# Differential attention: diagonal masks by bf16 products on TensorE instead of triangles on GpSimd, rotary work in two jobs, and local queries padded to 128 rows

## The chip, the cores and the metric

The kernel runs on one core of a Trainium2 chip. The metric is the device time of one execution in microseconds (us). TensorE's clock has two levels here, 1.2 and 2.4 GHz; the profile gives the granted clock of a stretch as a share of 2.4 GHz.

## The reference

The reference is a chain of eight residual layers over x of shape (8, 512, 256): differential attention, an expert layer, attention with local windows and routed tokens, the expert layer again, a state space layer, a quantised feed-forward layer, full attention, and the feed-forward layer again. Two of them matter here, cut to what is computed:

```python
# differential attention: 8 heads of two 16-wide maps, causal
q, k = rotary(rmsnorm(x @ Wq)), rotary(rmsnorm(x @ Wk))      # (B, T, 16, 16)
att = softmax(mask(q @ k.T / sqrt(16)))                      # 16 maps a batch, causal
y = (att[map 1] - lam * att[map 2]) @ v                      # 8 heads, 32 wide
out = (layernorm(y) * (1 - LAMBDA_INIT)) @ Wproj

# attention with windows ("light") and routed tokens ("heavy"): 8 heads, 64 wide
sim   = q @ look_around(k).T * 64 ** -0.5      # windows of 64, one to each side
light = softmax(where(valid, sim, -max)) @ v @ wo_l
heavy = softmax(hq @ hk.T * 64 ** -0.5) @ hv @ wo_h          # 256 chosen tokens
out   = light + scatter(heavy)
```

## The kernel before

The eight layers are eight stages with a barrier between them; the residual stays in SBUF. In each stage every engine runs a program of its own, and the engines wait for each other by semaphores. What stands in a stage's program is written out by slots: a loop `for s in range(first_slot, last_slot)` on each engine does the fixed work of slot s and then the side jobs that tables give it. An entry `(at, kind, i)` of a table is a job for slot 16 b + at of batch b (24 b + at in the routed stage). Nothing else decides the order.

**Differential attention** (`diff_attention`, tiles `da_`). A batch has 16 maps, called heads below, and a slot handles one of them. On TensorE slot s computes the scores of head s + 2 (`scores`, line 264): four products for the four key tiles of 128, with 512, 384, 256 and 128 query columns from the diagonal on. Their contraction is over 48 rows: the 16 dimensions stand there three times, as high and low parts in fp32r. They fill three units of PSUM, which rotate through three banks. ScalarE takes the exponential of each unit into `pt` (line 346). GpSimd then multiplies the four diagonal blocks of 128 x 128 with the triangle `da_tri` (`triangle`, lines 546 and 548). At each even slot TensorE makes the values of two heads (`values`, line 279), which waits for the triangles (`s_tri`); ScalarE copies them to `da_osb`, and TensorE turns them back ("back", line 315) for VectorE, which divides by the sums and subtracts the second map.

The side jobs prepare the batches ahead. "x" transposes the normalised input (line 293), "qk" makes the projections (line 138, three products for one), GpSimd squares and VectorE sums them, and ScalarE takes the square root (`rms`, line 394, which loads a table of functions and then loads that of the exponential again). In the job "rope" VectorE scales a quarter of q and k (line 478), waits for GpSimd's job "swap" (line 569, the sine part with halves exchanged), multiplies with the cosine (line 482) and adds (line 486). "turn" transposes a chunk (line 310) when all four quarters are done (`s_rope`), ScalarE and VectorE split it into `hi` and `lo` (lines 385, 428), two buffers of each, and SyncE writes it to DRAM by six DMAs ("spill", line 245); behind a batch's spills the same queue clears a share of the expert layer's regions. GpSimd's job "stack" reads the chunks back into `qT` and `kT` with the heads' rows stacked (line 580). "v" makes the value projections, "out" the output projection (line 326).

**Routed attention** (`routed_attention`, tiles `lb_`). There are 24 units a batch, 16 light and 8 heavy. A unit holds one head of two query tiles of 128. On TensorE `scores` first adds the window mask to a light unit by a product of the identity with `lb_maskb` in bf16 (line 1242, 512 columns), and then makes the two score products of 256 columns over the 64 dimensions of the head (line 1254; fp32, which the trace shows as two instructions each). Two heads share a chunk of 128 rows, and head `par` uses rows 64 par to 64 par + 63. Maxima, exponentials, sums and the scaling by them follow on VectorE, ScalarE, VectorE and GpSimd; `turn` transposes the result (line 1265), `values` multiplies with v (line 1291). Side jobs on TensorE make the projections q, k, hqk, v and hv, which ScalarE copies out of PSUM (line 1447 for q and k, 1452 for hqk).

Of the kernel before, what the change touches and what calls it, by code (L numbers as in the profile page):

```python
# [128 lines left out]
DA_ROWS = 48  # L129
DA_LAMBDA = 0.8 - 0.6 * math.exp(-0.3 * 4)  # L130
# [12 lines left out]
def diff_attention(core, w, a, spill, beside):  # L143
# [13 lines left out]
             (-17, "turn", 0), (-16, "turn", 1), (-15, "v", 0), (-14, "turn", 2), (-14, "v", 1), (-13, "turn", 3),  # L157
# [3 lines left out]
                    (-20, "rms", 0), (-20, "rope", 0), (-19, "rope", 1), (-19, "rope", 2), (-18, "rope", 3),  # L161
# [3 lines left out]
                  (-20, "swap", 0), (-19, "swap", 1), (-19, "swap", 2), (-18, "swap", 3),  # L165
# [18 lines left out]
    with own, ctx:  # L184
# [3 lines left out]
        def sem(name):  # L188
            return own.named("da_" + name)

        def pair(name, shape):
# [15 lines left out]
        raw_wqk, raw_wv = qk[:, 0:2, :], qk[:, 2, :].rearrange("p (c n) -> p c n", c=KC)  # L207
        mean, var = sb("mean", [P, NT * DA_H]), sb("var", [P, NT * DA_H])
# [6 lines left out]
        s_s, s_e, s_tri, s_av, s_osb, s_att, s_var, s_std2, s_ln, s_outT = (  # L215
            sem(x) for x in ("s", "e", "tri", "av", "osb", "att", "var", "std2", "ln", "outT"))
# [14 lines left out]
        with nc.Block() as block:  # L231
# [19 lines left out]
            def _(pe):  # L251
                def scores(n):
# [5 lines left out]
                    for u, tiles in enumerate(((0,), (3, 1), (2,))):  # L258
# [3 lines left out]
                        for j in tiles:  # L262
                            c0 = place_of[j] % T
                            last = nc.tensor.matmul(ps[:, S_BANK + unit % 3, c0:c0 + T - j * P],  # L264
                                                    kT[g][r:r + DA_ROWS, p, j * P:(j + 1) * P],
                                                    qT[g][r:r + DA_ROWS, p, j * P:T], start=True, stop=True)
                        last.then_inc(s_s, 1)

                def values(hv):
                    b, h = divmod(hv, DA_H)  # L270
                    pe.wait_ge(s_tri, 2 * (2 * hv + 2))
# [146 lines left out]
            def _(dve):  # L418
# [3 lines left out]
                def empty(job):  # L422
# [8 lines left out]
                    if kind == "back":  # L431
# [5 lines left out]
                        nc.vector.tensor_scalar(rr[:, r, :, 1:2], rr[:, r, :, 1:2], nlam[:, :], None, ALU.mult)  # L437
                        nc.vector.tensor_tensor(t1[:, :, :], sums[:, :, 0, 0:32], bcast(rr[:, r, :, 0], 2, 32), ALU.mult)
                        dve.drain()
# [5 lines left out]
                        nc.vector.tensor_tensor(att[:, b % 2, :, i, :], t1[:, :, :], t2[:, :, :], ALU.add)  # L445
# [30 lines left out]

                def rope(b, t):
                    nc.vector.tensor_tensor(groups(qk[:, t, :]), groups(qk[:, t, :]),
                                            bcast(srcp[:, t, :].rearrange("p (c r) -> p c r", r=4), 2, DA_D), ALU.mult)
                    dve.drain().then_inc(s_qn, 1)  # L480
# [28 lines left out]
                def rescale(b, i):  # L509
# [7 lines left out]
                jobs_of = {"normal": normal, "xlo": low_x, "sum": sum_squares, "rms": rms, "rope": rope,  # L517
                           "mean": mean_of, "centre": centre, "square": square, "var": variance, "scale": rescale}
                for x in vx:
                    nc.vector.memset(x[:, :, :, 32:33], 1.0)  # L520
                    nc.vector.memset(x[:, :, :, 33:64], 0.0)
# [19 lines left out]
            def _(pool):  # L541
                def triangle(n):
                    pool.wait_ge(s_e, 3 * n + 3)
                    tile = pt[:, n % RING, :]
                    three = bass.AP(tensor=tile.tensor, offset=tile.offset, ap=[tile.ap[0], [T, 3], [1, P]])
                    nc.gpsimd.tensor_tensor(three, three, bcast(w["da_tri"][:, :], 1, 3), ALU.mult).then_inc(s_tri, 1)  # L546
                    one = tile[:, place_of[1]:place_of[1] + P]
                    nc.gpsimd.tensor_tensor(one, one, w["da_tri"][:, :], ALU.mult).then_inc(s_tri, 1)

# [34 lines left out]
                for s in range(first_slot, last_slot):  # L584
                    for kind, b, i in pool_jobs.get(s, ()):
                        jobs_of[kind](b, i)
                    if 0 <= s + 1 < NS:
                        triangle(s + 1)
# [545 lines left out]
def routed_attention(core, w, a):  # L1134
# [34 lines left out]
    with own, ctx:  # L1169
# [17 lines left out]
        q, k = sb("q", [P, 2, T]), sb("k", [P, 2, LB_TP])  # L1187
# [1742 lines left out]
```

## Time and profile before

| | |
|---|---|
| times of three runs | 4897.9, 4904.13, 4906.65 us (median 4904.13) |
| the profiled execution | 4896.55 us |
| its span, first to last instruction | 4894.8 us |
| granted TensorE clock, mean | 0.892 |
| busy: TensorE, its weight loads | 3919.6 us (80%), 2599.4 us (53%) |
| busy: VectorE, ScalarE, GpSimd | 2934.8 (60%), 1749.0 (36%), 1554.0 us (32%) |

PE is TensorE's products and PEld its weight loads, which can lie beside products; DVE is VectorE, ACT ScalarE, POOL GpSimd, SP SyncE. The ends of products are modelled, so their starts say more than their durations. A share of the whole span is a mean over eight stages with different limits, so the stages must be read one by one: differential attention's loop lies between 106 and 640 us, routed attention's between 1296 and 2112 us.

### The profile page before, as it was taken

The numbers are of one execution on the slowest core, as the hardware profiler recorded it, in microseconds if no ns is written. First come the engines' busy times: TensorE is split into PE (matmuls) and PEld (weight loads), VectorE is DVE, ScalarE is ACT, GpSimd is POOL, SyncE is SP. The second block draws the span as 40 slices with busy tenths as digits, with TensorE's granted clock in tenths as the row PEclk, the third lists the DMA queues.
The fourth block names the chain that finished last, engine by engine and source line by source line (L and its number), as shares of the span: only waits on it lengthen the run. The fifth ranks groups of instructions, "written<-read, shape, count | busy, mean of one in ns | idle before, by whom it ended". The sixth has DMA issues, their size and how long they took to land. (4 is left out here: it accounts for less than half of the span.)

```text
span 4894.8 us, 59730 instructions
## 1 busy us (share of the span) xinstructions
PE 3919.6 (80%) x19240; PEld 2599.4 (53%) x19240; DVE 2934.8 (60%) x5538; ACT 1749.0 (36%) x3490; POOL 1554.0 (32%) x1463
## 2 busy tenths in 40 slices
PE   2888877994599999987993677774887788888888
PEld 2555556883477777766883334342554233333555
DVE  4566656664544445456664556556897466664898
ACT  2555543441344443443441232322111255545111
POOL 2555525445555444435445000000000433430000
PEclk7898988997799999988997788887998699998999
DMA  4988902553100000002554100000000544440000
GB/s 123 262 215 240 260 24 84 163 170 114 34 1 1 1 1 1 1 28 89 165 165 141 32 0 0 0 0 13 0 0 1 108 88 94 92 91 14 9 13 13
DMA packets 222619, 348.69 MB, mean 71 GB/s; under 512 B 34136, under 2 KB 127258, under 8 KB 216218
## 3 DMA queue, kind: packets, MB, share of 16 engines
q1 hardware_dynamic: 199706, 261.27, 17.7%
q0 software_dynamic: 22656, 84.24, 7.9%
q8 instruction: 131, 2.15, 0.2%
q14 instruction: 126, 1.03, 0.1%
HBM read 166.90 MB, written 169.87 MB: 69 GB/s over the span
## 5 line engine op out<-in xcount | busy, mean ns | idle before, releaser
L2532 DVE TENSOR_REDUCE ab_nmx<-banks 128x1 f32<-128x512 f32 x512 | 334.9, 687 | 226.8 <-PE banks L2348 226.0
L2586 POOL DMA_DIRECT2D ab_kT<-in_ab_ones x4 | 2.1, 535 | 1072.6 <-POOLq L2737 1072.6
L1620 POOL TENSOR_TENSOR lb_pq<-lb_pq,lb_rr 128x512 f32<-128x512 f32 x192 | 201.6, 1053 | 424.1 <-DVE lb_rr L1519 421.5
L2474 ACT ACTIVATE ab_pt<-banks 128x512 f32<-128x512 f32 x512 | 273.8, 600 | 94.8 <-PE banks L2358 83.0
L1514 DVE TENSOR_REDUCE lb_nmx<-banks 128x2 f32<-128x512 f32 x192 | 132.1, 688 | 278.1 <-PE banks L1254 277.1
L1402 ACT ACTIVATE lb_pq<-banks,lb_nmx 128x256 f32<-128x256 f32 x384 | 178.9, 471 | 301.0 <-DVE lb_nmx L1514 300.9
L2358 PE MATMUL banks<-ab_qT,ab_kT 49*128 49x512 f32 x512 | 232.1, 501 | 56.5 <-ACT ab_pt L2474 51.7
L2348 PE MATMUL banks<-ab_kT,ab_qT 48*128 48x512 f32 x512 | 239.6, 517 | 30.3 <-DMA ab_kT<-ab_spill 19.2
L2358 PEld LDWEIGHTS banks<-ab_qT,ab_kT 49*128 49x128 f32 x512 | 94.1, 198 | 271.9 <-ACT ab_pt L2474 158.7
L279 PE MATMUL banks<-da_pt,da_vx 128*64 128x512 f32 (+3 forms) x1024 | 183.5, 508 | 0.0
L346 ACT ACTIVATE da_pt<-banks 128x512 f32<-128x512 f32 (+1 forms) x384 | 174.9, 535 | 13.7 <-PE banks L264 12.6
L264 PE MATMUL banks<-da_qT,da_kT 48*128 48x512 f32 (+3 forms) x512 | 132.2, 377 | 40.9 <-ACT da_pt L346 32.1
L546 POOL TENSOR_TENSOR da_pt<-da_pt,w_da_tri 128x384 f32<-128x384 f32 x128 | 133.8, 1045 | 77.3 <-ACT da_pt L346 76.9
L1000 DVE CAST moe_a_h_hi<-moe_a_h_raw 128x512 fp32r<-128x512 f32 x124 | 88.6, 714 | 112.9 <-ACT moe_a_h_raw L873 112.0
L2369 PE MATMUL banks<-ab_pt,ab_vx 128*32 128x512 f32 x1024 | 152.7, 672 | 0.0
L1000 DVE CAST moe_b_h_hi<-moe_b_h_raw 128x512 fp32r<-128x512 f32 x124 | 85.8, 692 | 110.5 <-ACT moe_b_h_raw L873 109.6
L1084 POOL TENSOR_TENSOR moe_a_w_lo<-moe_a_w_raw,moe_a_w_hi 128x1024 fp32r<-128x1024 f32 x48 | 115.7, 2415 | 114.5 <-ACT moe_a_w_hi L880 106.8
L1084 POOL TENSOR_TENSOR moe_b_w_lo<-moe_b_w_raw,moe_b_w_hi 128x1024 fp32r<-128x1024 f32 x48 | 115.6, 2413 | 102.3 <-ACT moe_b_w_hi L880 94.9
L138 PE MATMUL banks<-moe_b_w_hi,moe_b_h_hi 128*128 128x256 f32 x496 | 143.8, 290 | 3.2 <-DVE residual L1029 3.2
L138 PE MATMUL banks<-moe_a_w_hi,moe_a_h_hi 128*128 128x256 f32 x496 | 143.7, 290 | 3.2 <-DVE residual L1029 3.2
L1254 PE MATMUL banks<-lb_k,lb_q 64*128 64x256 f32 x512 | 144.3, 402 | 0.0
L138 PE MATMUL banks<-moe_b_w_lo,moe_b_h_hi 128*128 128x256 f32 x496 | 141.5, 285 | 0.0
(534 smaller groups left out, 11347.9 us busy)
## 6 DMA issues: line engine op xcount, KB each, us to landing
moe_xs<-zero SPq DMA_DIRECT2D x71, 512.0 KB, 11.0
moe_ys<-zero SPq DMA_DIRECT2D x71, 512.0 KB, 11.8
moe_a_w_raw<-in_moe_w SPq DMA_DIRECT2D x48, 512.0 KB, 3.7
moe_b_w_raw<-in_moe_w SPq DMA_DIRECT2D x48, 512.0 KB, 3.7
da_spill<-da_hi SPq DMA_DIRECT2D x128, 128.0 KB, 2.4
ab_spill<-ab_hi SPq DMA_DIRECT2D x128, 128.0 KB, 2.4
da_qT<-da_spill POOLq DMA_DIRECT2D x32, 384.0 KB, 6.9
da_kT<-da_spill POOLq DMA_DIRECT2D x32, 384.0 KB, 10.6
```

The costliest lines, as they stand in the source:

```text
L138: done = core.nc.tensor.matmul(bank, a[i], b[j], start=(first and n == 0), stop=(last and n == len(terms) - 1))
L279: last = nc.tensor.matmul(ps[64 * sub:64 * sub + 64, AV_BANK + hv % 2, j * P:T], vx[b % 2][:, j, h, :], pt[:, (2 * hv + sub) % RING, c0:c0 ...
L346: nc.scalar.activation(pt[:, n % RING, c0:c1], ps[:, S_BANK + (3 * n + u) % 3, 0:c1 - c0], ACT.Exp, scale=1.0 / math.sqrt(DA_D)).then_inc( ...
L1000: nc.vector.tensor_copy(h_parts[0][:, n % 2, m, :], h_raw[:, m % 2, :])
L1084: nc.gpsimd.tensor_tensor(parts[1][:, l % 2, :, :], raw[:, :, :], parts[0][:, l % 2, :, :].bitcast(F32), ALU.subtract).then_inc(done, 1)
L1402: nc.scalar.activation(pq[:, n % RING, t, :], ps[:, S_BANK + n % 2, 2 * P * t:2 * P * t + 2 * P], ACT.Exp, bias=nmx[:, n % RING, t:t + 1], ...
L1620: nc.gpsimd.tensor_tensor(pq[:, n % RING, :, :], pq[:, n % RING, :, :], bcast(rr[:, n % RING, :], 2, 2 * P), ALU.mult).then_inc(s_p, 1)
L2348: nc.tensor.matmul(ps[:, MAX_BANK + n % 3, :], qT[b % 2][r:r + AB_ROWS, p, qt * P:(qt + 1) * P], kT[b % 2][r:r + AB_ROWS, p, :], start=Tru ...
L2358: nc.tensor.matmul(ps[:, EXP_BANK + n % 3, :], kT[b % 2][r:r + AB_ROWS + 1, p, j * P:(j + 1) * P], qT[b % 2][r:r + AB_ROWS + 1, p, :], sta ...
L2369: last = nc.tensor.matmul(ps[32 * i:32 * i + 32, SUM_BANK, :], vx[b % 2][:, j, h + i, :], pt[:, (4 * v + i) % RING, :], start=(j == 0), st ...
L2474: nc.scalar.activation(pt[:, s % RING, :], ps[:, EXP_BANK + s % 3, :], ACT.Exp, scale=AB_D ** -0.5).then_inc(s_e, 1)
L2532: nc.vector.tensor_reduce(nmx[:, g % 2, col:col + 1], ps[:, MAX_BANK + n % 3, :], op=ALU.max, axis=AX.X, negate=True).then_inc(s_mx, 1)
```

## The change

In differential attention each score product is followed by a second product into the same PSUM columns: the identity with a mask of 128 x 128 in bf16 that is 0 on and below the diagonal's allowed side and -2^100 elsewhere. The exponential then gives zeros there, the triangles on GpSimd and their semaphore are gone, and the values wait for the exponentials. The rotary work becomes a job "scaled" (all four quarters' scaling) and a job "rope" (the rest), with new slots; "turn" and "v" change places and slots. VectorE's end of a head needs one instruction less. In routed attention q and the heavy q get two copies, one for each head of a chunk, with the other head's 64 rows zero, so that the score products contract over all 128 rows.

```diff
+DA_MASK = 2.0 ** 100
...
-             (-17, "turn", 0), (-16, "turn", 1), (-15, "v", 0), (-14, "turn", 2), (-14, "v", 1), (-13, "turn", 3),
+             (-16, "v", 0), (-15, "v", 1), (-14, "turn", 0), (-13, "turn", 1), (-12, "turn", 2), (-11, "turn", 3),
...
-                    (-20, "rms", 0), (-20, "rope", 0), (-19, "rope", 1), (-19, "rope", 2), (-18, "rope", 3),
+                    (-20, "rms", 0), (-20, "scaled", 0), (-20, "scaled", 1), (-19, "scaled", 2), (-19, "scaled", 3),
+                    (-18, "rope", 0), (-18, "rope", 1), (-17, "rope", 2), (-17, "rope", 3),
...
-                  (-20, "swap", 0), (-19, "swap", 1), (-19, "swap", 2), (-18, "swap", 3),
+                  (-19, "swap", 0), (-19, "swap", 1), (-18, "swap", 2), (-17, "swap", 3),
...
                         for j in tiles:
                             c0 = place_of[j] % T
-                            last = nc.tensor.matmul(ps[:, S_BANK + unit % 3, c0:c0 + T - j * P],
-                                                    kT[g][r:r + DA_ROWS, p, j * P:(j + 1) * P],
-                                                    qT[g][r:r + DA_ROWS, p, j * P:T], start=True, stop=True)
+                            nc.tensor.matmul(ps[:, S_BANK + unit % 3, c0:c0 + T - j * P],
+                                             kT[g][r:r + DA_ROWS, p, j * P:(j + 1) * P],
+                                             qT[g][r:r + DA_ROWS, p, j * P:T], start=True, stop=False)
+                            last = nc.tensor.matmul(ps[:, S_BANK + unit % 3, c0:c0 + P], identb[:, :], maskb[:, :],
+                                                    start=False, stop=True)
                         last.then_inc(s_s, 1)
...
-                    pe.wait_ge(s_tri, 2 * (2 * hv + 2))
+                    pe.wait_ge(s_e, 3 * (2 * hv + 2))
...
-                        nc.vector.tensor_scalar(rr[:, r, :, 1:2], rr[:, r, :, 1:2], nlam[:, :], None, ALU.mult)
...
-                        nc.vector.tensor_tensor(att[:, b % 2, :, i, :], t1[:, :, :], t2[:, :, :], ALU.add)
+                        nc.vector.scalar_tensor_tensor(att[:, b % 2, :, i, :], t2[:, :, :], nlam[:, :], t1[:, :, :],
+                                                       ALU.mult, ALU.add)
...
+                def scaled(b, t):
+                    nc.vector.tensor_tensor(groups(qk[:, t, :]), groups(qk[:, t, :]),
+                                            bcast(srcp[:, t, :].rearrange("p (c r) -> p c r", r=4), 2, DA_D), ALU.mult).then_inc(s_qn, 1)
+
                 def rope(b, t):
-                    nc.vector.tensor_tensor(groups(qk[:, t, :]), groups(qk[:, t, :]),
-                                            bcast(srcp[:, t, :].rearrange("p (c r) -> p c r", r=4), 2, DA_D), ALU.mult)
-                    dve.drain().then_inc(s_qn, 1)
                     dve.wait_ge(s_swap, NT * b + t + 1)
...
+                nc.vector.tensor_scalar(maskb[:, :], w["da_tri"][:, :], 1.0, DA_MASK, ALU.subtract, ALU.mult)
+                nc.vector.tensor_copy(identb[:, :], core.ident[:, :])
...
-                    if 0 <= s + 1 < NS:
-                        triangle(s + 1)
...
-        q, k = sb("q", [P, 2, T]), sb("k", [P, 2, LB_TP])
+        q, k = sb("q", [P, 2, 2, T]), sb("k", [P, 2, LB_TP])
...
-        hqk = sb("hqk", [P, 2, 2, LB_SEL])
+        hq, hk = sb("hq", [P, 2, 2, LB_SEL]), sb("hk", [P, 2, LB_SEL])
...
                         if kind == "light":
-                            mine = q[r0:r0 + LB_D, c, qt * P:qt * P + P]
-                            keys = k[r0:r0 + LB_D, c, qt * P:qt * P + 2 * P]
+                            mine = q[:, c, par, qt * P:qt * P + P]
+                            keys = k[:, c, qt * P:qt * P + 2 * P]
                         else:
-                            mine = hqk[r0:r0 + LB_D, c, 0, t * P:t * P + P]
-                            keys = hqk[r0:r0 + LB_D, c, 1, :]
+                            mine = hq[:, c, par, t * P:t * P + P]
+                            keys = hk[:, c, :]
...
+                        if kind == "q":
+                            nc.scalar.copy(q[0:LB_D, chunk % 2, 0, :], bank[0:LB_D, :])
+                            nc.scalar.copy(q[LB_D:P, chunk % 2, 1, :], bank[LB_D:P, :]).then_inc(s_qk, 1)
+                        else:
+                            nc.scalar.copy(k[:, chunk % 2, LB_W:LB_W + T], bank).then_inc(s_qk, 1)
...
+                for x in (q, hq):
+                    nc.vector.memset(x[LB_D:P, :, 0, :], 0.0)
+                    nc.vector.memset(x[0:LB_D, :, 1, :], 0.0)
```

Removed lines that the added ones replace one for one, the semaphore `s_tri` and GpSimd's function `triangle` are left out. How this moves the instructions is seen best in the engines' programs. On TensorE, before, one head's scores and the values of a pair, in the differential loop without side jobs (the last number of a row is the product's columns):

```order
L264 MATMUL banks<-da_qT,da_kT 128x512
L264 MATMUL banks<-da_qT,da_kT 128x128
L264 MATMUL banks<-da_qT,da_kT 128x384
L264 MATMUL banks<-da_qT,da_kT 128x256
L279 MATMUL banks<-da_pt,da_vx 64x512 x2
```

The same place with the change:

```order
L267 MATMUL banks<-da_qT,da_kT 128x512
L270 MATMUL banks<-da_maskb,da_identb 128x128
L267 MATMUL banks<-da_qT,da_kT 128x128
L270 MATMUL banks<-da_maskb,da_identb 128x128
L267 MATMUL banks<-da_qT,da_kT 128x384
L270 MATMUL banks<-da_maskb,da_identb 128x128
L267 MATMUL banks<-da_qT,da_kT 128x256
L270 MATMUL banks<-da_maskb,da_identb 128x128
L284 MATMUL banks<-da_pt,da_vx 64x512 x2
```

Each of the four score products has a mask of 128 columns behind it, so products over 48 and over 128 rows alternate. On VectorE, before, the rotary work of a batch ahead of the loop (`da_srcp` is the scaling, `w_da_cos` the cosine, `da_rot` GpSimd's sine part):

```order
L474 RECIPROCAL da_srcp<-da_ssum 128x128
L478 TENSOR_TENSOR da_qk<-da_qk,da_srcp 128x512
L482 TENSOR_TENSOR da_qk<-da_qk,w_da_cos 128x512
L486 TENSOR_TENSOR da_qk<-da_qk,da_rot 128x512
L478 TENSOR_TENSOR da_qk<-da_qk,da_srcp 128x512
L482 TENSOR_TENSOR da_qk<-da_qk,w_da_cos 128x512
L486 TENSOR_TENSOR da_qk<-da_qk,da_rot 128x512
```

And with the change:

```order
L478 RECIPROCAL da_srcp<-da_ssum 128x128
L482 TENSOR_TENSOR da_qk<-da_qk,da_srcp 128x512 x4
L487 TENSOR_TENSOR da_qk<-da_qk,w_da_cos 128x512
L491 TENSOR_TENSOR da_qk<-da_qk,da_rot 128x512
L487 TENSOR_TENSOR da_qk<-da_qk,w_da_cos 128x512
L491 TENSOR_TENSOR da_qk<-da_qk,da_rot 128x512
```

All four scalings now stand before the first product with the cosine, which waits for GpSimd.

## Rows read from the trace of the kernel before

**Rows 1.** Busy time by stretch: length, PE, PEld, DVE, ACT, POOL, clock, DMA, GB/s.

```profile
106.00:206.00 100.00, 78.99 (x390) 49.13 (x391) 50.80 (x84) 48.97 (x99) 52.81 (x67) 0.77 0.78 206
206.00:541.00 335.00, 282.65 (x1502) 174.85 (x1504) 227.75 (x399) 174.34 (x353) 191.01 (x241) 0.89 0.86 245
541.00:640.00 99.00, 93.30 (x535) 57.32 (x532) 47.05 (x121) 59.59 (x120) 46.52 (x66) 0.93 0.67 182
1296.00:2112.00 816.00, 811.64 (x4703) 589.84 (x4704) 391.96 (x898) 354.23 (x1059) 385.75 (x341) 1.00 0.00 1
```

**Rows 2.** Waits from 106 to 640 us: total us, times, longest us.

```profile
PE banks L310 <- DVE da_qk L486: 45.3, 7, 9.7
...
PE banks L264 <- ACT da_pt L346: 32.1, 20, 3.1
...
PEld banks L279 <- POOL da_pt L546: 4.3, 18, 0.3
```

**Rows 3.** TensorE's timeline, differential attention: start us, us, merged count, idle before.

```profile
304.87 1.28 PE L264 MATMUL banks<-da_qT,da_kT 48*128 48x512 f32 x4 [3.10 <-ACT da_pt L346]
...
312.19 0.90 PE L264 MATMUL banks<-da_qT,da_kT 48*128 48x512 f32 x4
313.01 2.37 PE L279 MATMUL banks<-da_pt,da_vx 128*64 128x512 f32 x16
315.32 0.90 PE L264 MATMUL banks<-da_qT,da_kT 48*128 48x512 f32 x4
...
324.99 1.08 PE L310 MATMUL banks<-ident,da_qk 128*128 128x128 f32 x4 [6.40 <-DVE da_qk L486]
326.00 1.54 PE L264 MATMUL banks<-da_qT,da_kT 48*128 48x512 f32 x4
327.47 4.53 PE L279 MATMUL banks<-da_pt,da_vx 128*64 128x512 f32 x16
331.94 2.53 PE L326 MATMUL banks<-w_da_wo,x_normed_T 128*128 128x256 f32 x8
```

**Rows 4.** TensorE's timeline, routed attention.

```profile
1501.18 1.99 PE L1355 MATMUL banks<-w_lb_wkvh,lb_gT 128*128 128x256 f32 x8
...
1503.02 0.38 PE L1242 MATMUL banks<-lb_maskb,lb_identb 128*128 128x512 bf16 x1
1503.33 1.13 PE L1254 MATMUL banks<-lb_k,lb_q 64*128 64x256 f32 x4
1504.38 0.66 PE L1265 MATMUL banks<-ident,lb_pq 128*128 128x128 f32 x4
...
1507.42 0.66 PE L1265 MATMUL banks<-ident,lb_pq 128*128 128x128 f32 x4
1508.00 1.08 PE L1291 MATMUL banks<-lb_pt,lb_hv 128*64 128x256 f32 x8
```

**Rows 5.** Timeline of weight loads (PEld) at the mask of rows 4.

```profile
1502.80 0.10 PEld L1242 LDWEIGHTS banks<-lb_maskb,lb_identb 128*128 128x128 bf16 x1
1503.32 0.73 PEld L1254 LDWEIGHTS banks<-lb_k,lb_q 64*128 64x128 f32 x4 [0.42 <-issue]
```

**Rows 6.** TensorE's timeline, full attention: last score product, then the values.

```profile
4270.72 0.49 PE L2348 MATMUL banks<-ab_kT,ab_qT 48*128 48x512 f32 x1
4271.14 1.06 PE L2369 MATMUL banks<-ab_pt,ab_vx 128*32 128x512 f32 x8
```

**Rows 7.** Busy time by stretch, where the granted clock fell; columns of rows 1.

```profile
322.00:333.00 11.00, 8.01 (x27) 4.35 (x28) 8.91 (x13) 1.95 (x4) 8.56 (x13) 0.54 0.78 140
4275.00:4279.00 4.00, 4.00 (x13) 0.71 (x13) 1.57 (x3) 0.59 (x1) 3.72 (x6) 0.57 0.62 136
```

**Rows 8.** Timeline of all engines ahead of the differential loop.

```profile
64.23 1.26 POOL L569 TENSOR_TENSOR da_rot<-da_qk,w_da_sin 128x512 f32<-128x512 f32 x1 [2.20 <-DVEq L480]
...
74.06 1.30 PE L310 MATMUL banks<-ident,da_qk 128*128 128x128 f32 x5 [20.65 <-DVE da_qk L486]
```

**Rows 9.** Timeline at the start of the routed stage, VectorE.

```profile
1250.62 0.27 DVE L1577 MEMSET lb_junk<- 128x256 uint32 x1 [1.10 <-PEq L59]
```

More of the change, by code:

```diff
@@ L207, in diff_attention @@
         raw_wqk, raw_wv = qk[:, 0:2, :], qk[:, 2, :].rearrange("p (c n) -> p c n", c=KC)
+        identb, maskb = sb("identb", [P, P], BF16), sb("maskb", [P, P], BF16)
         mean, var = sb("mean", [P, NT * DA_H]), sb("var", [P, NT * DA_H])
@@ L214, in diff_attention @@
             sem(x) for x in ("xn", "raw", "xhi", "xlo", "qkv", "v", "sq", "sum", "rms", "qn", "swap", "rope", "thi", "hl"))
-        s_s, s_e, s_tri, s_av, s_osb, s_att, s_var, s_std2, s_ln, s_outT = (
-            sem(x) for x in ("s", "e", "tri", "av", "osb", "att", "var", "std2", "ln", "outT"))
+        s_s, s_e, s_av, s_osb, s_att, s_var, s_std2, s_ln, s_outT = (
+            sem(x) for x in ("s", "e", "av", "osb", "att", "var", "std2", "ln", "outT"))
         s_spill = [sem(f"spill{i}") for i in range(CHUNKS)]
@@ L436, in empty @@
                         dve.drain()
-                        nc.vector.tensor_scalar(rr[:, r, :, 1:2], rr[:, r, :, 1:2], nlam[:, :], None, ALU.mult)
                         nc.vector.tensor_tensor(t1[:, :, :], sums[:, :, 0, 0:32], bcast(rr[:, r, :, 0], 2, 32), ALU.mult)
-                        dve.drain()
                         nc.vector.tensor_tensor(t2[:, :, :], sums[:, :, 1, 0:32], bcast(rr[:, r, :, 1], 2, 32),
@@ L515, in rescale @@
                     nc.vector.tensor_tensor(heads_of(b), heads_of(b), bcast(mean[:, :], 2, 32), ALU.mult).then_inc(s_ln, 1)
-                jobs_of = {"normal": normal, "xlo": low_x, "sum": sum_squares, "rms": rms, "rope": rope,
+                jobs_of = {"normal": normal, "xlo": low_x, "sum": sum_squares, "rms": rms, "scaled": scaled, "rope": rope,
                            "mean": mean_of, "centre": centre, "square": square, "var": variance, "scale": rescale}
+                nc.vector.tensor_scalar(maskb[:, :], w["da_tri"][:, :], 1.0, DA_MASK, ALU.subtract, ALU.mult)
+                nc.vector.tensor_copy(identb[:, :], core.ident[:, :])
                 for x in vx:
@@ L541, in _ @@
             def _(pool):
[L542 to L548, printed above, removed]
                 def high_x(b, i):
@@ L1234, in scores @@
                     b, m, kind, i, par = of(n)
-                    r0, c = LB_D * par, (LB_FC * b + m) % 2
+                    c = (LB_FC * b + m) % 2
                     bank = ps[:, S_BANK + n % 2, :]
@@ L1445, in empty @@
                             act.wait_ge(s_s, 6 * (chunk - 2) + 4)
-                        dst = q[:, chunk % 2, :] if kind == "q" else k[:, chunk % 2, LB_W:LB_W + T]
-                        nc.scalar.copy(dst, bank).then_inc(s_qk, 1)
+                        if kind == "q":
[3 more added lines that the diff above has]
+                            nc.scalar.copy(k[:, chunk % 2, LB_W:LB_W + T], bank).then_inc(s_qk, 1)
                         act.drain().then_inc(free, 1)
@@ L1451, in empty @@
                             act.wait_ge(s_s, 6 * (chunk - 2) + 6)
-                        nc.scalar.copy(hqk[:, chunk % 2, :, :],
-                                       bank.rearrange("p (r n) -> p r n", r=2)).then_inc(s_hqk, 1)
+                        nc.scalar.copy(hq[0:LB_D, chunk % 2, 0, :], bank[0:LB_D, 0:LB_SEL])
+                        nc.scalar.copy(hq[LB_D:P, chunk % 2, 1, :], bank[LB_D:P, 0:LB_SEL])
+                        nc.scalar.copy(hk[:, chunk % 2, :], bank[:, LB_SEL:2 * LB_SEL]).then_inc(s_hqk, 1)
                         act.drain().then_inc(free, 1)
```

## The prediction

> **What bounds the kernel now.** Only two of the eight stages are touched, and a barrier stands behind each, so what a stage gains or loses goes straight into the time. I read busy time by stretch first [rows 1]. In the routed stage (1296 to 2112 us) TensorE is busy 811.64 of 816 us at a granted clock of 1.00: it is the bound, and everything else is below half. In the loop of differential attention (106 to 640 us) TensorE is busiest too, but at 0.77, 0.89 and 0.93 of its clock. The waits [rows 2] say where it stands still there: 45.3 us for the rotary work (line 486 before the turning transposes of line 310) and 32.1 us for exponentials. The timeline [rows 3] shows that it otherwise issues without a pause. So in both stages I count TensorE's time, and see which waits are left.
>
> **What a change of row mode costs.** A product over 64 rows (or 48) and one over 128 rows use the array differently. In the routed stage the mask product over 128 rows has 512 columns, 0.213 us at 2.4 GHz; the 64-row product behind it starts 0.31 us later [rows 4], so the array runs empty for 0.10 us. The weights of that product are not loaded meanwhile: the load starts only with it, after 0.42 us in which the load side stood still [rows 5]. Its four products take 1.05 us; eight products of the same 256 columns over 128 rows take 1.84 us up to the mask at 1503.02, of which 0.11 is their first load, so four cost 0.86. The 64-row group thus pays 0.19 more: a bare load of 0.11 and about 0.09 of emptying at its end. A score product of the 48-row kind with 512 columns, freshly loaded and followed by another mode, takes 0.42 us [rows 6]: 0.21 of columns and 0.21 of load and emptying.
>
> On this a rule of the Trainium skill speaks for a cheaper change. The page "TensorE: Matmul & The Clock Gate", section "Step-by-step: what each phase is for", says that TensorE pulls a weight load ahead of running products when the row groups don't conflict or a background buffer is free. By it three score loads of 0.107 us and four mask loads of 0.016 us in each head would be hidden, 0.38 us a head, 49 us in all, and the sum below would be 4859 us. The stalled load of [rows 5] is against it in just this order of products, and I go by the row.
>
> **The masks in differential attention.** Now a head's four score products (512, 128, 384 and 256 columns) stay in one mode: 0.82 us from 312.19 to 313.01 [rows 3]. With a 128-row mask behind each, every product stands alone: 1280 columns are 0.53 us, and four times 0.21 make 1.37. A mask of 128 columns is 0.053 us, the emptying behind it 0.095, and its load lies between nothing and 0.05: four transposes of 128 columns (0.11 each with both passes) take 0.58 us before another mode follows [rows 4], which leaves 0.05 for a bare load of 32-bit weights. The mask's weights are bf16 and their load row is short, 0.10 us [rows 5]; I take 0.016. Four masks are 0.66 us, the head 2.03, and 1.2 us are added. Where 128-row work follows (transposes, projections: half of the heads), the last emptying and a bare load fall away, so 1.05 there. 64 x 1.2 + 64 x 1.05 = 143 us; with the mask load at nothing 135, at 0.05 us 161.
>
> **What goes away there.** The turning transposes move from slots -17 to -13 of their batch to -14 to -11, and the rotary products from -20 to -18 into two jobs at -20 to -17. So two or three slots lie between the last rotary addition and the first turn, 10 us or more at the new pace; one wait was at most 9.7 us. All 45 us go [rows 2]. Of the 32.1 us for exponentials about 25 are one wait of 3.10 us in each batch, at 304.87 [rows 3], when ScalarE loads two tables for the square roots. TensorE now works 1.2 us longer on the scores just before it, so 1.9 us of each are left; the rest of the 32.1, short waits, goes. That is -17. The values no longer wait for GpSimd: -4 [rows 2]. Before the loop the four rotary quarters follow each other at 3.46 us, since GpSimd idles 2.20 us for each [rows 8]; with the scalings issued ahead GpSimd and VectorE overlap, and the first turn at 74.06 comes about 5 us sooner, the value projections, now ahead of it, another 2: -7.
>
> Nothing is charged for GpSimd, VectorE or ScalarE here: GpSimd is busy 191 of 335 us [rows 1] and loses its triangles, VectorE loses one instruction a head pair, ScalarE is busy 174. Each turn is followed by six spill DMAs on SyncE's queue, ahead of the batch's share of clearing DMAs; chunks 0 and 1 now turn five and four slots before GpSimd's stack job at slot -9, where they had eight and seven. The queue is as long as before and a slot takes over 4 us; what it costs if that cover is too short is a rival below.
>
> **TensorE's clock.** From [rows 1], (1 - clock) x 2 x length gives 46 + 74 + 14 = 134 us at the lower of its two levels, 1.2 GHz. There scores and values take 1.47 + 4.47 us (326.00 to 331.94) against 0.82 + 2.31 (312.19 to 315.32) [rows 3], 1.9 times. With some 27 of the 134 us spent waiting, 0.47 x 107 = 50 us are lost now. From 322 to 333 us it was at 0.54, around the 6.40 us wait [rows 3, 7], a wait that will be gone. But between two groups of values TensorE will now do 4.5 us of short 48-row products, masks and transposes with empty moments between them, where it did 2.3. In full attention, which has 48-row scores too, the clock was at 0.57 from 4275 to 4279 us with TensorE busy throughout [rows 7]: a long wait is not needed. I allow 16 us lost in the first 100 us (now 46 us at the lower level, a third of them waiting: 15 of the 50) and 17 falls of 2.2 us (half of 4.47) after them, one in each batch behind the table loads, the others in head pairs without side work, most of them in the last two batches, which make no projections for later ones: 54, so +4. Bounds: 20 (only the table loads, and a better start) and 16 + 56 x 2.2 = 139, a fall in every pair.
>
> **The routed stage.** The mode changes go: 0.10 entering, 0.19 in the group, 0.05 for the bare load of the transposes behind it: 0.34 us. A unit with heavy scores has no mask of its own but enters from 128-row work just so. 192 x 0.34 = 65, of which I count 64; a 128-row product of 256 columns costs no more, as its 1.84 us for eight shows. The cover is there: ScalarE is at 354 of 816 us [rows 1], and two or three copies in place of one add at most 0.6 us to each of 64 jobs; VectorE and GpSimd stay below half even of a stage of 752 us. Ahead of the loop VectorE zeroes the padding, 3072 elements in four instructions before it signals that it is ready: by 0.27 us for 256 [rows 9] 2.5 to 3, I take +2.5.
>
> **The sum**, against the profiled execution of 4896.55 us (span 4894.8, 1.75 us around it): +143 - 45 - 17 - 4 - 7 + 4 for differential attention, -64 + 2.5 for the routed stage, +12.5 in all, 4909 us. That execution is 7.6 us below the median of the runs shown, 4904.13, so for a median I say 4916.
>
> **Rivals.** Under 0.2%, about 10 us, a measurement of this kernel tells nothing from no change.
> - *The clock holds*: only the table loads bring it down. For it: it stays at 1.00 in the routed stage, where TensorE empties the array at each change of mode [rows 1]. Against: the routed products are long. 54 falls to about 20, and some short waits go with it: 4876. It decides for faster from 22 us less than I allow. 0.21.
> - *The clock falls in most pairs*: 139 in place of 54, and 4956 to 5001. Full attention shows such a fall [rows 7], but the loop here stood at 0.93 in its last 99 us, which have the least side work [rows 1]. 0.12.
> - *The spill comes late*: turn 2 reuses the buffer of turn 0 two slots later instead of three, and ScalarE, then TensorE, waits for six DMAs beside the clearing of the expert regions (DMA share 0.86 [rows 1]). 5 us a batch: 4956. Neither wait shows now, and the batch gets longer. 0.06.
> - *Loads pulled ahead*: 4867 on the median's scale, 0.05.
>
> **How the numbers follow.** My sum has 0.50; with its mask load and clock known to some 18 us it gives 4898 to 4934: slower 0.24, same 0.22, faster 0.04. The clock that holds adds 0.20 faster and 0.01 same; loads pulled ahead 0.05 faster; the two slow rivals 0.18 slower; 0.06 I leave to causes I don't see, 0.03 faster, 0.01 same, 0.02 slower. Faster 0.32, same 0.24, slower 0.44. The range 4868 to 4958 leaves out most of the every-pair case and the lowest end of the fast ones.
>
> **What would show it.** A score group with masks of 2.0 us, and a load that waits behind each; no wait of the turning transposes for the rotary work; the differential loop some 75 us longer, though its waits are 60 us less; the routed loop of 752 us at clock 1.00, with four score products at 0.86 us. Wrong would make it a score group of 1.6 us or less, a granted clock in the loop above 0.95 or below 0.85, or a new wait for the stacked DMAs.

## The result

The changed kernel takes 4913.37 us (median of 20 runs), the kernel before 4901.2 us beside it: a ratio of 1.0026, 95% interval 1.0018 to 1.0034, slower by 12 us. The prediction was 4916 us, and its sum was +12.5 us. The profiled execution of the changed kernel has a span of 4911.2 us, 16.4 more than the one before.

### The profile page after: what moved, and what is told of

Same layout as the page of the kernel before. It is cut to its first block and busy times, and to the rows that moved or that the text cites. A ratio compares the mean times of both kernels' runs of the same rounds, so it can differ in the third digit from the quotient of the medians.

```text
span 4911.2 us, 60377 instructions
## 1 busy us (share of the span) xinstructions
PE 3989.9 (81%) x19689; PEld 2683.7 (55%) x19752; DVE 2895.2 (59%) x5480; ACT 1796.7 (37%) x3586; POOL 1370.9 (28%) x1207
## 5 line engine op out<-in xcount | busy, mean ns | idle before, releaser
L267 PE MATMUL banks<-da_qT,da_kT 48*128 48x512 f32 (+3 forms) x512 | 223.7, 437 | 23.9 <-ACT da_pt L351 14.2
L351 ACT ACTIVATE da_pt<-banks 128x512 f32<-128x512 f32 (+1 forms) x384 | 186.7, 528 | 73.0 <-PE banks L270 69.3
L267 PEld LDWEIGHTS banks<-da_qT,da_kT 48*128 48x128 f32 x512 | 99.9, 195 | 79.9 <-issue 30.9
L139 PE MATMUL banks<-moe_a_x_hi,moe_a_w_hi 128*128 128x512 f32 x248 | 107.6, 434 | 42.4 <-ACT moe_a_h_raw L870 27.3
```

Of the source, the lines that this page charges most:

```text
L139: done = core.nc.tensor.matmul(bank, a[i], b[j], start=(first and n == 0), stop=(last and n == len(terms) - 1))
L351: nc.scalar.activation(pt[:, n % RING, c0:c1], ps[:, S_BANK + (3 * n + u) % 3, 0:c1 - c0], ACT.Exp, scale=1.0 / math.sqrt(DA_D)).then_inc( ...
```

## The profile after

Busy time by stretch shows the two stages that were touched, the differential loop in three parts and then the routed loop, with the columns of [rows 1]:

```profile
97.00:197.00 100.00, 98.22 (x444) 55.60 (x444) 42.08 (x68) 46.16 (x89) 22.26 (x25) 0.80 0.70 184
197.00:601.00 404.00, 395.19 (x1999) 231.22 (x1999) 212.98 (x398) 200.74 (x388) 83.25 (x89) 0.92 0.77 216
601.00:701.00 100.00, 96.44 (x494) 52.35 (x491) 26.24 (x76) 49.89 (x93) 2.00 (x4) 0.93 0.48 150
1367.00:2122.00 755.00, 744.53 (x4653) 614.18 (x4714) 387.39 (x898) 388.12 (x1155) 384.30 (x341) 1.00 0.00 1
```

The differential loop begins at 97 us (before: 106) and lasts 604 us (534). The routed loop lasts 755 us (816), still at a clock of 1.00. In the differential loop TensorE is now busy for 98% of the time, GpSimd for 18%. TensorE's timeline of one head's scores, with the values behind it:

```profile
345.41 0.49 PE L267 MATMUL banks<-da_qT,da_kT 48*128 48x512 f32 x1
345.83 0.23 PE L270 MATMUL banks<-da_maskb,da_identb 128*128 128x128 bf16 x1
345.99 0.32 PE L267 MATMUL banks<-da_qT,da_kT 48*128 48x128 f32 x1
...
347.25 0.23 PE L270 MATMUL banks<-da_maskb,da_identb 128*128 128x128 bf16 x1
347.41 0.65 PE L284 MATMUL banks<-da_pt,da_vx 128*64 128x512 f32 x2
```

From the first score to the values it is 2.00 us, against 0.82 before [rows 3]. Read the starts: 0.42 us from the first score to its mask (0.21 of columns), and 0.16 from a mask to the next score (0.053 of columns). The weight loads of the same head show why:

```profile
345.83 0.10 PEld L270 LDWEIGHTS banks<-da_maskb,da_identb 128*128 128x128 bf16 x1 [0.24 <-issue]
345.99 0.18 PEld L267 LDWEIGHTS banks<-da_qT,da_kT 48*128 48x128 f32 x1
```

Each load starts with its own product, never under the one before. Behind a head's last mask it depends on what follows. The values, over 128 rows too but 64 columns wide, start 0.16 us after it (347.41). In another head, transposes over 128 rows and 128 columns start 0.07 us after the mask, and their load starts at 360.81, under it:

```profile
360.80 0.23 PE L270 MATMUL banks<-da_maskb,da_identb 128*128 128x128 bf16 x1
360.87 0.61 PE L320 MATMUL banks<-ident,da_osb 128*128 128x128 f32 x4
```

So neither the mask itself nor the step from bf16 to fp32 makes the gap, and a step to 64 columns makes one as a step between 48 and 128 rows does. TensorE's own waits in the differential loop, all of them (line, what it waited for, total us, times, longest us):

```profile
PE banks L267 <- ACT da_pt L351: 14.2, 8, 2.1
PE banks L267 <- DMA da_kT<-da_spill: 9.8, 1, 9.8
```

No turn waits for the rotary work, and no value for a triangle [rows 2]. The eight waits for the square roots' tables are 2.1 us at most instead of 3.1. (The 9.8 us for the stacked transfers are the wait of the loop's first score, 8.7 us before.) In the routed stage the timeline of products and then of loads, at a mask:

```profile
1574.56 0.38 PE L1239 MATMUL banks<-lb_maskb,lb_identb 128*128 128x512 bf16 x1
1574.77 1.03 PE L1251 MATMUL banks<-lb_k,lb_q 128*128 128x256 f32 x4
1575.64 0.60 PE L1262 MATMUL banks<-ident,lb_pq 128*128 128x128 f32 x4
```

```profile
1574.56 0.84 PEld L1251 LDWEIGHTS banks<-lb_k,lb_q 128*128 128x128 f32 x4
```

The scores begin 0.21 us behind the mask (before 0.31) and take 0.87 (1.05) [rows 4]. The first load of the scores starts at 1574.56, a product ahead of its use, where before it stood still [rows 5]. VectorE's padding ahead of that loop:

```profile
1321.84 0.91 DVE L1588 MEMSET lb_q<- 64x1024 f32 x1 [0.25 <-issue]
...
1324.69 0.48 DVE L1589 MEMSET lb_hq<- 64x512 f32 x1
```

From 1321.84 to the end of the last zeroing it is 3.3 us.

## The experiments

The changed kernel was first taken apart (the first three kernels), then the price of a mask was tested (the next three), then the waits (the rest). Ratios are to the kernel before, timed beside each.

**e1_padding**: the routed stage's part of the diff alone.

> The kernel before with the padded q and heavy q of the routed stage alone. Theory (each change between 64 and 128 rows cost 0.34 us a unit, and the padding is paid in 3.4 us of zeroing): the routed loop 62 us shorter, the span 59 us shorter, 0.988 of the time before; the differential stage as before within 3 us. Rival (the two expert layers, 10 and 6 us longer in the profile of the changed kernel, are made slower by the padding or by the code around it): only some 45 us shorter, 0.991, with both expert layers 6 to 10 us longer than before.

Measured: 0.9878 (0.9861 to 0.9895), 4850.66 against 4907.29 us. In the profile the routed loop:

```profile
1299.00:2056.00 757.00, 745.17 (x4656) 614.51 (x4719) 386.30 (x898) 389.14 (x1156) 384.49 (x341) 1.00 0.00 1
```

The theory holds. The expert layers' products took 480 and 478 us here, 478 and 477 before, 485 and 483 in the profile of the changed kernel. The 13 us that the changed kernel has more there, in layers that the change does not touch, do not come with the padding.

**e2_rotary**: the tables and functions of the rotary work and VectorE's end of a head alone; triangles stay.

> The kernel before with the rotary work in two jobs, the new slots of turns and value projections, and VectorE's shorter end of a head; triangles stay on GpSimd, the routed stage as before. Theory (the turning transposes stood still for the rotary chain alone, and nothing else is late behind it): no wait of a turn in the loop, 45 us less there, 9 less ahead of it, and 5 to 10 less of the clock's loss: 60 us shorter, 0.988. Rival (as heads follow each other faster without masks, two slots are too short for the chain, or the stacked transfers come late): turns or scores wait again and only half is won, 30 us, 0.994.

Measured: 0.9961 (0.9947 to 0.9974). The rival is nearer: a wait comes back, though at the value projections and not at the turns or scores, and 19 us are won where it said 30. TensorE's largest waits in the loop of 531 us:

```profile
PE banks L265 <- ACT da_pt L347: 31.3, 21, 3.1
PE banks L138 <- DVE residual L448: 25.0, 5, 5.5
```

The turns wait no more; now the value projections (line 138) wait for a bank that VectorE has not emptied (line 448, the output projection's addition). The timeline of all engines shows what held VectorE:

```profile
304.08 1.06 POOL L581 DMA_DIRECT2D da_qT<-da_spill  x2
...
305.13 1.01 POOL L581 DMA_DIRECT2D da_kT<-da_spill  x2
306.15 1.28 POOL L570 TENSOR_TENSOR da_rot<-da_qk,w_da_sin 128x512 f32<-128x512 f32 x1
...
307.46 3.23 DVE L483 TENSOR_TENSOR da_qk<-da_qk,w_da_cos 128x512 f32<-128x512 f32 x1 [2.78 <-POOL da_rot L570]
...
313.44 0.68 DVE L448 TENSOR_TENSOR residual<-banks,residual 128x512 f32<-128x512 f32 x1
...
314.18 0.58 PE L138 MATMUL banks<-da_wv_hi,da_xT_hi 128*128 128x256 f32 x1 [5.55 <-DVE residual L448]
```

GpSimd issues the stacked transfers, two triangles ahead of them, before the last sine product. VectorE's queue stands at the product with the cosine for it. That product then takes 3.23 us, beside two pairs of triangles, where it takes 0.68 with GpSimd idle (last section). Everything behind, the emptying of a bank too, comes late.

**e3_masks**: the masks alone, old tables.

> The kernel before with the mask products in place of the triangles alone, all tables as before. Theory (the masks add 1.2 or 1.05 us to each head, and longer slots hide part of the waits that the old tables leave): TensorE's work in the loop up by 143 us, the wait for the tables of the square root 28 to 15, the waits of turns 45 to some 20, so about 93 us longer, 1.019. Rival (the rotary chain gets longer with the slots, and its waits stay): 120 us longer, 1.024.

Measured: 1.0172 (1.0158 to 1.0185), 82 us over the kernel before, 11 less than the theory. Waits in the loop of 608 us:

```profile
PE banks L266 <- ACT da_pt L350: 14.2, 8, 2.1
...
PE banks L314 <- DVE da_qk L490: 6.2, 1, 6.2
```

With the turns at their old slots their waits fall from 45.3 to 6.2 us. The masks alone (longer slots, a GpSimd without triangles) remove nearly all that the prediction had credited to the moved jobs.

**e4c_pairs**: on the changed kernel, two scores, their masks, the other two, their masks.

```diff
+                    score(0, 0)
+                    score(3, 1)
+                    mask(0, 0).then_inc(s_s, 1)
+                    mask(3, 1)
+                    score(1, 1)
+                    score(2, 2)
+                    mask(1, 1).then_inc(s_s, 1)
+                    mask(2, 2).then_inc(s_s, 1)
```

> The changed kernel with the same eight products of a head in another order: two score products, their two masks, the other two, their two masks, so that the row mode changes four times a head instead of eight. Theory (a mask's price is the change of mode in and out): two of the four loads of 0.107 us and four of the eight emptyings of about 0.1 go, the score group with masks takes 1.4 us instead of 2.00, 75 us less of TensorE's work in the loop; some 10 us come back as waits because ScalarE gets the first scores later: 4845 us, 0.987 of before. Rival (the price is that of the mask product itself, or of switching between fp32 and bf16 weights): group 1.8 to 2.0 us, at most 25 us won on the changed kernel, 0.998 of before or slower.

Measured: 0.9857 (0.9834 to 0.9879), 4832.4 us. The same eight products:

```profile
390.32 0.56 PE L263 MATMUL banks<-da_qT,da_kT 48*128 48x512 f32 x2
390.81 0.29 PE L269 MATMUL banks<-da_maskb,da_identb 128*128 128x128 bf16 x2
391.02 0.56 PE L263 MATMUL banks<-da_qT,da_kT 48*128 48x384 f32 x2
391.52 0.29 PE L269 MATMUL banks<-da_maskb,da_identb 128*128 128x128 bf16 x2
391.73 0.65 PE L298 MATMUL banks<-da_pt,da_vx 128*64 128x512 f32 x2
```

1.41 us instead of 2.00 by order alone. The loop is 522 us, with 25.4 us of waits for exponentials, 11 more than in the changed kernel: the price of telling ScalarE later. The granted clock is 0.93 there against 0.90. All four masks behind all four scores, two changes a head, was not measured.

**e6_same_rows**: each mask as two products over the head's own 64 rows, with two half identities.

```diff
-                            last = nc.tensor.matmul(ps[:, S_BANK + unit % 3, c0:c0 + P], identb[:, :], maskb[:, :],
-                                                    start=False, stop=True)
+                            for half in range(2):
+                                last = nc.tensor.matmul(ps[:, S_BANK + unit % 3, c0:c0 + P], identb[r:r + 64, half, :],
+                                                        maskb[r:r + 64, half, :], start=False, stop=(half == 1))
```

> The changed kernel with each mask as two products over 64 rows (half an identity each, at the rows of the head), twice as many mask products, but none over 128 rows between the scores. Theory (the price is the change between the two row modes): the four scores take their 0.82 us of before and eight masks 0.053 each, 1.25 to 1.35 us a group instead of 2.00, some 85 us less in the loop: 4828 us, 0.984 of before. Rival (the price is a product's own start or the switch between fp32 and bf16 weights): eight masks cost twice what four do, the group takes 2.6 us or more, 4990 us, 1.017.

Measured: 0.9859 (0.9837 to 0.988), 4833.97 us.

```profile
393.53 0.50 PE L267 MATMUL banks<-da_qT,da_kT 48*128 48x512 f32 x1
393.87 0.28 PE L271 MATMUL banks<-da_maskb,da_identb 64*128 64x128 bf16 x2
393.97 0.30 PE L267 MATMUL banks<-da_qT,da_kT 48*128 48x128 f32 x1
...
395.00 0.65 PE L285 MATMUL banks<-da_pt,da_vx 128*64 128x512 f32 x2
```

Twice as many masks, still switching between fp32 and bf16, take 1.47 us, where the rival said 2.6 or more: so it is the row mode that costs, not the types and not a product's start. Two masks take 0.10 us here where one over 128 rows took 0.16.

**e7_twice**: every mask twice in a row, on the changed kernel.

> The changed kernel with every mask product made twice in a row (the second adds -2^100 once more, the result is the same). Theory: a mask behind a mask costs its 128 columns alone, 0.053 to 0.07 us, 4 x 128 of them 27 to 36 us: 4943 us, 1.006 of the changed kernel. Rival (each mask product costs the 0.16 us that lie between a mask's start and the next score's): 82 us, 4995, 1.017 of the changed kernel.

Measured: 1.0034 (1.0017 to 1.0052), 1.0008 of the changed kernel, 4 us (uncertain by some 10) instead of 27 to 36. The second mask costs what was expected, 0.06 us:

```profile
391.96 0.23 PE L270 MATMUL banks<-da_maskb,da_identb 128*128 128x128 bf16 x1
392.02 0.22 PE L272 MATMUL banks<-da_maskb,da_identb 128*128 128x128 bf16 x1
392.17 0.32 PE L267 MATMUL banks<-da_qT,da_kT 48*128 48x128 f32 x1
```

But the loop got only 14 us longer (618 us), and there the granted clock rose:

```profile
97.00:715.00 618.00, 604.04 (x3440) 343.93 (x3440) 281.50 (x541) 300.87 (x568) 106.89 (x118) 0.93 0.70 195
```

It is 0.90 over the changed kernel's loop (0.80, 0.92 and 0.93 over 100, 404 and 100 us).

**e8_no_masks**: the rotary edit without triangles and without masks. The causal mask of the differential layer is left out.

> The kernel with the rotary work in two jobs, without masks and without triangles: the causal mask of the differential layer is left out, all else computed. Theory (with the rotary edit alone the value projections waited 25 us for a bank because GpSimd's triangles kept back the last sine product and so VectorE): those waits go too, no wait but that for the square root's tables is left (8 x 3.1 us), TensorE's work in the loop as before: loop 465 us instead of 533, 4825 us, 0.984. Rival (the slots without masks are too short for the rotary chain, whoever does the masks): the value projections or turns still wait 20 us or more, 4850 us, 0.990.

Measured: 0.9874 (0.9853 to 0.9895). Waits in the loop of 480 us:

```profile
PE banks L265 <- ACT da_pt L347: 35.7, 22, 4.4
...
PE banks L138 <- DVE residual L448: 0.2, 1, 0.2
```

The 25 us of e2_rotary are gone, so GpSimd's triangles were behind them. The loop is 15 us over the 465 expected: the waits for exponentials did not shrink, and the clock is 0.90.

**e10_stack_later, e13_values_only, e14_stack_only**: triangles, rotary edit and padding, with both moves or one of them.

```diff
-             (-16, "v", 0), (-15, "v", 1), (-14, "turn", 0), (-13, "turn", 1), (-12, "turn", 2), (-11, "turn", 3),
+             (-15, "v", 0), (-14, "v", 1), (-14, "turn", 0), (-13, "turn", 1), (-12, "turn", 2), (-11, "turn", 3),
...
-                  (-9, "stack", 0), (-9, "stack", 1), (-1, "stack", 2), (-1, "stack", 3)]
+                  (-9, "stack", 0), (-9, "stack", 1), (0, "stack", 2), (0, "stack", 3)]
```

> Triangles on GpSimd kept, no mask products; the padding of the routed stage and the rotary edit as changed, and two slots moved: GpSimd issues the stacked transfers of chunks 2 and 3 one slot later (0 instead of -1), behind the last sine product instead of ahead of it, and the value projections come one slot later (-15 and -14). Padding and rotary edit alone gave 0.988 and 0.996, so without the moves 0.984 would be expected. Theory (the value projections' 25 us of waits came from the last sine product, which stood behind the stacked transfers and two triangles): those waits go, and with them 15 us of the clock's loss, 4780 us, 0.976. Rival (GpSimd is too full with triangles for the rotary chain whatever the order): the waits stay at half or more, 4805 us or above, 0.980 to 0.984.

> The kernel of e10_stack_later with the stacked transfers back at slot -1, so that only the value projections have moved (a slot of 3 us later). If the stacked transfers ahead of the last sine product were the cause of the waits: a slot covers 3 us of each of the five waits of 5.5, so 10 us of 25 stay, as waits of the value projections or of the product behind them; 4800 to 4805 us, 0.980. If e10_stack_later won by the slot alone: 4792 us, 0.978, the wait no larger than its 9.

> The kernel of e10_stack_later with the value projections back at slots -16 and -15, so that only the stacked transfers have moved. If they were the cause: the last sine product comes 2 us sooner, and of each 5.5 us 3 stay; 4805 us, 0.980. If GpSimd's triangles alone keep it back: the waits stay at 25 us, 4820 us, 0.984.

Measured: both moves 0.9778 (0.9759 to 0.9796), the value projections alone 0.9851 (0.9815 to 0.9886), the stacked transfers alone 0.9786 (0.9755 to 0.9818). The waits for line 448 in the loops, in this order:

```profile
PE banks L316 <- DVE residual L448: 9.1, 4, 2.4
```

```profile
PE banks L316 <- DVE residual L448: 27.4, 5, 5.8
```

```profile
PE banks L138 <- DVE residual L448: 12.2, 4, 3.1
```

With the value projections moved alone the wait is whole, and only stands at the product that is then first (line 316); neither forecast for that kernel came true. Moving the transfers behind the last sine product halves the wait, and alone it wins as much as both moves. Without triangles none of it stayed, with the transfers at the old slot (e8_no_masks); what keeps the other half in e14_stack_only was not tested.

**e11_roots_later, e12_pairs_roots**: ScalarE's two square roots behind the exponentials of an even slot, on e10_stack_later and on e4c_pairs.

```diff
-    scalar_table = [(-21, "rms", 0), (27, "std", 0)]
+    scalar_table = [(-22, "rms", 0), (26, "std", 0)]
...
-                    for kind, b, i in scalar_jobs.get(s, ()):
-                        root(kind, b)
                     if 0 <= s + 2 < NS:
                         exponentials(s + 2)
+                    for kind, b, i in scalar_jobs.get(s, ()):
+                        root(kind, b)
```

> The kernel of e10_stack_later with ScalarE's two square roots one slot earlier and behind that slot's exponentials instead of ahead of them, in a slot in which TensorE makes values. Theory (TensorE waits 3.1 us a batch because the two table loads stand ahead of exponentials, and behind them some 1.7 us of values cover them): the wait falls to 1 to 1.5 us a batch, 13 to 16 us less, and up to 10 us less of the clock's loss: 4760 us, 0.971. Rival (the copies and exponentials behind the roots are late by as much, so the wait only moves): within 5 us of e10_stack_later.

> The kernel of e4c_pairs with the two square roots moved as in e11_roots_later. Theory: the wait for the tables, 26 us in eight batches, falls to 10, and 5 to 10 us of the clock's loss go: 4810 us, 0.981. Rival (the wait only moves): within 5 us of e4c_pairs, 0.986.

Measured: 0.9752 (0.9734 to 0.977), 4781.01 us, and 0.9806 (0.9785 to 0.9827), 4806.03 us. The waits for exponentials in the first and in the second, and the loops:

```profile
PE banks L265 <- ACT da_pt L347: 19.2, 21, 1.5
```

```profile
PE banks L263 <- ACT da_pt L365: 10.4, 10, 2.5
```

```profile
97.00:588.00 491.00, 457.70 (x2418) 284.49 (x2419) 315.89 (x541) 280.55 (x569) 308.20 (x374) 0.89 0.85 246
```

```profile
97.00:591.00 494.00, 482.98 (x2924) 292.71 (x2925) 284.78 (x541) 290.41 (x568) 103.25 (x118) 0.97 0.85 244
```

13 and 15 us of waiting went, as the theory says. e11_roots_later won no clock (0.90 and 0.89) and is 11 us faster than e10_stack_later, which itself came out 12 us over its forecast; so it falls short of the 0.971 expected. It is the fastest kernel of the study, 2.5% below the kernel before, and it has no mask products.

## Why the prediction was right, and where its account was not

**The masks, +143.** Right. At full clock a head's group takes 2.01 us where values follow (2.03 worked out) and 1.91 elsewhere, before 0.84 and 0.83: 1.18 and 1.08 are added where 1.2 and 1.05 were worked out, 144 us over 64 heads of each kind. (The prediction's own two products make 144, too.) That the price is the change of row mode is shown from two sides: half the changes take 0.59 us off the group (e4c_pairs), and none between scores and masks 0.53 although the masks are doubled (e6_same_rows). With that falls the rival of loads pulled ahead, which went by the Trainium skill, page "TensorE: Matmul & The Clock Gate", section "Step-by-step: what each phase is for": at a change of row mode no load was pulled ahead, and each starts with its own product (345.83). Within one mode the rule agrees with the trace: in the padded routed stage the scores' first load starts 0.21 us ahead of its product.

**The turning transposes, -45.** The number came true, the credit did not. The step that fails is the credit to the new slots: "So two or three slots lie between the last rotary addition and the first turn", and from that "All 45 us go". e3_masks has the old slots and still loses 39 of the 45: the masks had paid for it, by longer slots or by a GpSimd without triangles, which that kernel does not separate. The new slots without masks take these waits away as well, but win only 19 us (e2_rotary), since the lateness of the rotary chain moves on to the value projections. On top of the masks the rotary edit is worth some 12 us by timed runs, with an uncertainty nearly as large (1.0172 of before with masks alone; the changed kernel without its padding, 1.0026 + 0.0122, is 1.0148), and 14 by the profiles, to the start of the expert layer. The sum was right since the prediction counted each wait once, under whichever heading. As an account of the two edits it would have misled: +126 for the masks (143 - 17 - 4 + 4) and -52 for the rotary edit were foretold, +82 and -12 to -19 were measured.

"Nothing is charged for GpSimd, VectorE or ScalarE" held only because the triangles left at the same time; with them there, VectorE's queue behind the sine product is the next thing late.

**Exponentials -17, triangles -4.** 32.1 fell to 14.2 us, 18 less; the triangles' wait is gone.

**Ahead of the loop, -7.** The first score stands at 97 us instead of 106, 9 us earlier. Right.

**The clock, +4.** From the windows, (1 - clock) x 2 x length gives 40 + 65 + 14 = 119 us at the lower level, against 134 before; by the prediction's own factor and with its 27 us of waits now some 15, 0.47 x 104 = 49 us are lost, as much as before. The size is right within 5 us, the places are not: behind the first 100 us the clock fell eleven times and not 17, each time within 15 us of a wait for the tables, and not most often in the last two batches. Both clock rivals are out: neither did it hold, nor did it fall in each pair.

**The differential stage, and some luck.** Its loop got 70 us longer where the terms gave 81 (143 - 45 - 17 - 4 + 4; the "some 75 us" among the prediction's signs is not their sum). The clock has 5 of these 11 us, the rest is not assigned. With the 9 us ahead of the loop the whole stage is 61 us longer in this profile, where 74 were summed. The timed runs ask for 72: the changed kernel's 12 us and the 60 that padding alone saves. Most of the difference lies in the two expert layers, which the diff does not touch and for which the prediction has no term. Their products, from the first to the last of each layer, take 960 to 968 us together in the five profiled kernels with masks over 128 rows, and 950 to 957 us in the nine others, e6_same_rows with its masks over 64 rows among them. Why was not tested. So it is partly luck that the sum of +12.5 us met +12: it had the differential stage some 13 us too long, and about 10 us that it left out made up for that.

**The routed stage, -64 + 2.5.** Its loop is 61 us shorter, and alone the padding is worth 60 (e1_padding). Right, by the row that was read for it. The zeroing takes 3.3 us; 2.5 was taken for it, where [rows 9] scaled by elements gives 3.2.

**The spill.** TensorE never waited behind it, and ScalarE waited for it 1.5 us in all, 0.9 at most: the late-spill rival is out.

## What to carry to other kernels

Price a TensorE instruction by what stands beside it: a product of 0.05 us cost 0.3 us wherever it changed the row mode in and out, so put products of one mode together, or give all of them one mode, as the padding did in the routed stage. A layer that an edit does not touch can change as well (here about 10 us), so compare every stage before calling a sum right. When a change both lengthens the work and removes waits, ask whether the waits would go by the lengthening alone; run each part alone before crediting it. An engine that waits in order hands its lateness on: a moved consumer (turns, then value projections) only changes which product stands still, while moving what is ahead of the late producer (GpSimd's transfers) halved the wait.

## What was unexpected of the hardware

Extra TensorE work came with a higher clock. e7_twice adds 512 products of 0.06 us and its loop grows by 14 us, with the granted clock at 0.93 instead of 0.90. It is not this profile alone: over whole executions the mean clock is 0.898 in its ten timed runs and 0.895 in the changed kernel's twenty. e12_pairs_roots has masks and e11_roots_later none, and their loops are 494 us at 0.97 and 491 us at 0.89. What sets the clock apart in them (less standing still, or more done in a stretch) was not separated.

VectorE's instructions last longer when they meet a product of GpSimd. The product with the cosine (128x512, 28 of them) in e2_rotary and in the changed kernel, and then the addition behind it in the changed kernel, by groups of VectorE's instructions in the loop:

```profile
L483 DVE TENSOR_TENSOR da_qk<-da_qk,w_da_cos 128x512 f32<-128x512 f32 x28 | 40.5, 1445 | 16.7 <-POOL da_rot L570 16.7
```

```profile
L487 DVE TENSOR_TENSOR da_qk<-da_qk,w_da_cos 128x512 f32<-128x512 f32 x28 | 19.1, 681 | 0.0
L491 DVE TENSOR_TENSOR da_qk<-da_qk,da_rot 128x512 f32<-128x512 f32 x28 | 39.3, 1403 | 2.4 <-issue 0.4
```

The cosine's mean is 1445 ns with the triangles (1052 in e14_stack_only, with the stacked transfers moved) and 681 without them. But the triangles are not the whole cause: without any, the addition has a mean of 1403. Fourteen of its 28 take 0.69 us. The other fourteen take 1.6 or 2.6 us, and each of these ends 0.55 us behind a sine product of GpSimd. The same is seen ahead of the loop (GpSimd, then VectorE, which ends at 66.73, 0.54 us after GpSimd):

```profile
64.61 1.58 POOL L568 TENSOR_TENSOR da_rot<-da_qk,w_da_sin 128x512 f32<-128x512 f32 x1 [2.06 <-DVE da_qk L491]
65.14 1.59 DVE L491 TENSOR_TENSOR da_qk<-da_qk,da_rot 128x512 f32<-128x512 f32 x1
```

So an edit of the slots also decides which of VectorE's instructions meets one of GpSimd's. The Trainium skill, page "GPSIMD Engine Reference", section "1. Specifications", says that GpSimd's ways into SBUF are shared with VectorE, with contention for instructions of two SBUF inputs; these products have two, and the rows agree.
